# A routed expert loop with a deeper software pipeline, and ranks by a scan and two matmuls

**Profile.** The page is one execution under the profiler, slowest core; times in us unless marked ns, Lnnn a source line. Parts: engine busy times, 40 slices in busy tenths (PEclk is TensorE's granted clock), DMA queues, the critical chain, the costliest instruction groups (busy, mean ns, idle before and its releaser), DMA issues. The chain is left out here.

```text
span 352.7 us, 5248 instructions; the slowest of 8 cores (324.2 to 352.7 us)
## 1 busy us (share of the span) xinstructions
PE 287.0 (81%) x1714; PEld 194.3 (55%) x1714; DVE 185.4 (53%) x493; ACT 142.5 (40%) x317; POOL 100.1 (28%) x109
## 2 busy tenths in 40 slices
PE   7489988959788830687999999999999797987960
PEld 3366554647566620344766666676666553756650
DVE  6637552323233315488888778888831451422322
ACT  1103203323233320479657757766677301322320
POOL 9300025655646430107101102000000006464450
PEclk9788869998989985599899999999999858998995
DMA  7960101111101013002000200200000001110113
GB/s 189 330 239 21 41 7 45 39 38 38 47 30 46 30 40 109 2 0 45 16 2 2 59 2 0 62 2 1 2 2 1 31 1 37 37 46 30 39 36 92
DMA packets 6713, 16.19 MB, mean 46 GB/s; under 512 B 1760, under 2 KB 2912, under 8 KB 6688
## 3 DMA queue, kind: packets, MB, share of 16 engines
q1 hardware_dynamic: 4256, 10.88, 10.4%
q0 software_dynamic: 2432, 4.99, 4.5%
HBM read 10.75 MB, written 3.54 MB: 41 GB/s over the span
## 5 line engine op out<-in xcount | busy, mean ns | idle before, releaser
L1054 DVE TENSOR_REDUCE s_row_max<-s_bank 128x1 f32<-128x512 f32 x128 | 80.6, 683 | 14.7 <-PE s_bank L1183 14.6
L993 ACT ACTIVATE s_prob<-s_bank 128x512 f32<-128x512 f32 x128 | 69.0, 607 | 31.1 <-PE s_bank L1211 30.4
L726 PE MATMUL f_bank<-w_in,f_xt 128*128 x152 | 57.9, 507 | 15.4 <-ACT f_xt L565 12.1
L651 DVE TENSOR_TENSOR hid<-hid,f_bank 128x352 f32<-128x352 f32 x38 | 19.8, 521 | 80.5 <-PE f_bank L726 51.3
L1211 PE MATMUL s_bank<-s_q_st,k_pad 128*128 128x256 f32 x256 | 56.0, 308 | 0.8 <-ACT s_whole L980 0.6
L533 POOL DMA_INDIRECT f_x_slot<-x_rows,f_x_index x38 | 36.8, 970 | 63.1 <-DVE f_x_index L640 52.1
L1183 PE MATMUL s_bank<-k_pad,s_q_st 128*128 128x512 f32 x128 | 52.7, 426 | 1.9 <-DVE s_row_max L1054 1.5
L1211 PEld LDWEIGHTS s_bank<-s_q_st,k_pad 128*128 128x128 f32 x256 | 43.8, 192 | 18.2 <-ACT s_prob L993 8.5
L538 POOL DMA_INDIRECT y_rows<-f_y_slot,f_y_index x38 | 37.3, 981 | 44.9 <-ACT f_y_slot L579 40.4
L726 PEld LDWEIGHTS f_bank<-w_in,f_xt 128*128 128x128 f32 x152 | 27.4, 200 | 28.8 <-issue 21.5
L742 PE MATMUL f_bank<-w_out,f_hid_t 128*128 x228 | 33.4, 284 | 4.1 <-ACT f_y_slot L579 4.1
(11 more groups left out here) (135 smaller groups left out, 285.5 us busy)
## 6 DMA issues: line engine op xcount, KB each, us to landing
w_in<-in_w_in SPq DMA_DIRECT2D x4, 704.0 KB, 11.0
w_out<-in_w_out SPq DMA_DIRECT2D x2, 768.0 KB, 15.6
k_pad<-s_k_st SPq DMA_DIRECT2D x12, 128.0 KB, 2.4
f_y_in<-y_rows SPq DMA_DIRECT2D x2, 512.0 KB, 6.1
pack_b<-in_pack_b SPq DMA_DIRECT2D x1, 777.0 KB, 18.3
f_x_slot<-x_rows,f_x_index POOLq DMA_INDIRECT x38, 2.5
y_rows<-f_y_slot,f_y_index POOLq DMA_INDIRECT x38
x<-in_x SPq DMA_DIRECT2D x2, 256.0 KB, 4.5
```

The costliest lines, as they stand in the source:

```text
L726: nc.tensor.matmul(bank_of[j % 2][:, 0:HID], xt[j % 2][:], c.w_in[:, bass.ds(e, 1), n, :].rearrange("p a h -> p (a h)"), start=True, stop= ...
L993: nc.scalar.activation(prob[n % (2 * GH)][:].rearrange("p a q -> p (a q)"), e_bank(n)[:], ACT.Exp, scale=SCALE).then_inc(exp_done, 1)
L1054: nc.vector.reduce_max(row_max[u % 2][:, t, h, half:half + 1], p_s[n % RING][:], AX_X).then_inc(max_done, 1)
```

**Starting point.**

| what | value |
|---|---|
| time, median of 3 runs | 354.62 us |
| time of the profiled execution | 354.54 us |
| its span, slowest core (4) | 352.7 us |
| TensorE matmul busy | 287.0 us (81%) |
| VectorE, ScalarE, GpSimd busy | 185.4, 142.5, 100.1 us |
| gate and up matmuls (L726), 152 | 57.9 us |
| down matmuls (L742), 228 | 33.4 us |
| copy of y by ScalarE (L579), 38 | mean 277 ns |
| gather (L533), 38, issue to landing | median 2.5 us |
| `keep_warm` matmuls in the feed-forwards (L146), 28 | 21.2 us, mean 907 ns |

**Task.**

```python
x = x + attn_a(layernorm(x), ...)     # linear attention, 8 heads; x is (4, 1024, 128) f32
x = x + ffn(layernorm(x), Wg, W1, W2, W3)
x = x + attn_b(layernorm(x), ...)     # softmax attention, 16 heads of 8
x = x + ffn(layernorm(x), Wg, W1, W2, W3)

def ffn(x, Wg, W1, W2, W3):           # D = 128, H = 352, E = 8 experts, top 2
    scores = xt @ Wg.T
    topk_scores, topk_idx = jax.lax.top_k(scores, 2)
    gate = silu(jnp.einsum('td,ehd->teh', xt, W1))
    up = jnp.einsum('td,ehd->teh', xt, W2)
    y = jnp.einsum('teh,edh->ted', gate * up, W3)
    w = jnp.einsum('tke,tk->te', jax.nn.one_hot(topk_idx, 8), topk_scores)
    return jnp.einsum('te,ted->td', w, y)
```

**Patch.** In step j TensorE now multiplies tile j by gate and up, transposes the gated product of tile j - 2 and x of tile j + 2 into one PSUM bank, and multiplies tile j - 4 by the down weights. VectorE copies both transposes at once, ScalarE no longer copies x, and y has two banks. The GpSimd program is as it was. For the ranks, VectorE sums the chosen flags over the token tiles by a scan, and two matmuls take the place of T + 1; one unused matmul fewer stands ahead of the ranks and of the table; the comparison for the table takes four items in one instruction; and two buffers are set by three memsets at the start of the stage.

```diff
...
     ITEMS = T * TOP
     CODES = S + S % 2
     AHEAD = 6
-    WARM_RANK, WARM_TABLE, WARM_GATHER = 2, 2, 3
+    WARM_RANK, WARM_TABLE, WARM_GATHER = 1, 1, 3
+    PITCH = T + 2
+    GROUP = 4
+
+    XT_LEAD, HID_LAG, DOWN_LAG = 2, 2, 4
+    STEPS = range(-XT_LEAD, S + DOWN_LAG)
     with ExitStack() as ctx:
         s = Stage(nc, c, ctx, tag)
         sem = s.sem
...
         best_at = s.sb("best_at", [P, T, 8], U32)
         best_atf = s.sb("best_atf", [P, T, TOP])
         onehot = s.sb("onehot", [P, T, TOP, E])
-        chosen = s.sb("chosen", [P, T, E], F32R)
+        chosen = s.sb("chosen", [P, E, PITCH], F32R)
+        running = s.sb("running", [P, E, PITCH], F32R)
+        keep = s.sb("keep", [P, E, PITCH])
         before, ones = s.sb("before", [P, P], F32R), s.sb("ones", [P, P], F32R)
         padded_count = s.sb("padded_count", [P, E + 1])
         minus_round = s.sb("minus_round", [P, E + 1])
...
         experts_over = s.sb("experts_over", [1, S])
         expert = s.sb("expert", [1, S], I32)
         x_slot = s.sb("x_slot", [P, S, D])
-        xt = [s.sb(f"xt{u}", [P, P]) for u in range(2)]
         hid = padded.hid
-        hid_t = [s.sb(f"hid_t{u}", [P, HID_PAD]) for u in range(2)]
+        turned = [s.sb(f"turned{u}", [P, HID_PAD + P]) for u in range(3)]
         y_slot = s.sb("y_slot", [P, S, D])
         y_in = [s.sb(f"y_in{u}", [P, TOP, HALF, D]) for u in range(2)]
         silu_warm = s.sb("silu_warm", [P, 1])
 
         bank = [s.psum(f"bank{n}", [P, 512]) for n in range(8)]
         p_xnt, p_score, p_rank, p_table = bank[0:2], bank[2:4], bank[4], bank[5]
-        p_gate, p_up, p_hid, p_x, p_y = bank[0:2], bank[2:4], bank[4:6], bank[6], bank[7]
+        p_gate, p_up, p_turn, p_y = bank[0:2], bank[2:4], bank[4:6], bank[6:8]
 
...
         gathered = [sem(f"gathered{u}") for u in range(AHEAD + 2)]
...
+
+        def turns(j):
+
+            hidden, x = 0 <= j - HID_LAG < S, 0 <= j + XT_LEAD < S
+            return hidden, x
+
+        def turned_at(j):
+
+            return j + XT_LEAD + 1
 
         block = ctx.enter_context(nc.Block())
 
...
 
             nc.scalar.activation(silu_warm[:], c.ident[:, 0:1], ACT.Silu)
 
-            def copy_xt(j):
-                act.wait_ge(xt_ready, j + 1)
-                if j >= 2:
-
-                    act.wait_ge(up_ready, j - 1)
-                nc.scalar.activation(xt[j % 2][:], p_x[:, 0:P], ACT.Copy).then_inc(xt_copied, 1)
-
-            copy_xt(0)
-            for j in range(S + 2):
-                if j < S:
-                    act.wait_ge(gate_ready, j + 1)
-                    if j >= HID_RING:
-
-                        act.wait_ge(hid_t_ready, j - HID_RING + 1)
+            for j in STEPS:
+                if 0 <= j < S:
+                    act.wait_ge(both_ready, j + 1)
                     nc.scalar.activation(hid[j % HID_RING][:, 0:HID], p_gate[j % 2][:, 0:HID], ACT.Silu).then_inc(silu_done, 1)
-                if j + 1 < S:
-                    copy_xt(j + 1)
-                if j >= 2:
-                    act.wait_ge(y_ready, j - 1)
-                    nc.scalar.activation(y_slot[:, j - 2, :], p_y[:, 0:D], ACT.Copy).then_inc(y_copied, 1)
+                done = j - DOWN_LAG
+                if done >= 0:
+                    act.wait_ge(y_ready, done + 1)
+                    nc.scalar.activation(y_slot[:, done, :], p_y[done % 2][:, 0:D], ACT.Copy).then_inc(y_copied, 1)
             if next_norm is not None:
 
                 nc.scalar.activation(silu_warm[:], c.ident[:, 0:1], ACT.Sqrt)
...
 
             own.did(nc.vector.memset(minus_round[:], -ROUND))
             own.did(nc.vector.memset(padded_count[:, 0:1], ROUND))
+            own.did(nc.vector.memset(chosen[:].bitcast(F32), 0.0))
+            ones_set = own.did(nc.vector.memset(keep[:], 1.0))
+            own.wait(ones_set)
+            own.did(nc.vector.memset(keep[:, :, 0:1], 0.0))
             norm.invert(dve, own, range(HALF, T), 2)
             for t in range(HALF, T):
                 norm.apply(c.xn[:, t, :], t).then_inc(xn_ready, 1)
...
             then(nc.vector.tensor_copy(best_atf[:], best_at[:, :, 0:TOP]))
             then(nc.vector.tensor_tensor(onehot[:], c.iota.unsqueeze(1).unsqueeze(1).broadcast_to([P, T, TOP, E]),
                                          best_atf[:].unsqueeze(3).broadcast_to([P, T, TOP, E]), ALU.is_equal))
-            nc.vector.tensor_tensor(chosen[:], onehot[:, :, 0, :], onehot[:, :, 1, :], ALU.add).then_inc(chosen_ready, 1)
+            then(nc.vector.tensor_tensor(chosen[:, :, 1:T + 1].rearrange("p e t -> p t e"), onehot[:, :, 0, :], onehot[:, :, 1, :], ALU.add))
+            nc.vector.tensor_tensor_scan(running[:].rearrange("p e t -> p (e t)"), keep[:].rearrange("p e t -> p (e t)"),
+                                         chosen[:].bitcast(F32).rearrange("p e t -> p (e t)"), 0.0, ALU.mult, ALU.add).then_inc(chosen_ready, 1)
 
 
             dve.wait_ge(rank_ready, 1)
-            rank = p_rank[:, 0:(T + 1) * E].rearrange("p (t e) -> p t e", e=E)
+            rank = p_rank[:, 0:E * PITCH].rearrange("p (e t) -> p t e", e=E)
             then(nc.vector.tensor_scalar(padded_count[:, 1:], rank[:, T, :], (P - 1) / 2.0, ROUND, ALU.add, ALU.add))
             then(nc.vector.tensor_tensor_scan(bases[:], padded_count[:], minus_round[:], 0.0, ALU.add, ALU.add))
             then(nc.vector.tensor_tensor(place_of[:], rank[:, 0:T, :], bases[:, 0:E].unsqueeze(1).broadcast_to([P, T, E]), ALU.add))
...
                 slot_value[:], in_slot[:], rows.rearrange("p t k -> p (t k)").unsqueeze(2).broadcast_to([P, ITEMS, CODES]), ALU.mult))
             own.wait(own.n)
             low = minus_low[:].rearrange("p t k -> p (t k)")
-            for n in range(ITEMS):
-                nc.vector.tensor_scalar(at_row[:, n, :], c.pack_r["minus_iota"], low[:, n:n + 1], None, ALU.is_equal).then_inc(item_ready, 1)
+            for n in range(0, ITEMS, GROUP):
+                nc.vector.tensor_tensor(at_row[:, n:n + GROUP, :], c.pack_r["minus_iota"].unsqueeze(1).broadcast_to([P, GROUP, P]),
+                                        low[:, n:n + GROUP].unsqueeze(2).broadcast_to([P, GROUP, P]), ALU.is_equal).then_inc(item_ready, 1)
 
             dve.wait_ge(table_ready, 1)
             then(nc.vector.scalar_tensor_tensor(out=unused[:], in0=p_table[:, 0:CODES], scalar=0.0, in1=spare, op0=ALU.is_equal, op1=ALU.mult))
...
             then(nc.vector.tensor_reduce(experts_over[:], ended[:], axis=AX_X, op=ALU.add))
             nc.vector.tensor_copy(expert[:], experts_over[:]).then_inc(expert_ready, 1)
 
-            for j in range(S + 1):
-                if j < S:
+            for j in STEPS:
+                if 0 <= j < S:
                     dve.wait_ge(silu_done, j + 1)
-                    dve.wait_ge(up_ready, j + 1)
                     h = hid[j % HID_RING][:, 0:HID]
                     nc.vector.tensor_tensor(h, h, p_up[j % 2][:, 0:HID], ALU.mult).then_inc(mult_done, 1)
-                if j >= 1:
-                    dve.wait_ge(hid_t_ready, j)
-                    if j >= 3:
-
-                        dve.wait_ge(y_ready, j - 2)
-                    nc.vector.tensor_copy(hid_t[(j - 1) % 2][:], p_hid[(j - 1) % 2][:, 0:HID_PAD]).then_inc(hid_t_copied, 1)
+                hidden, x = turns(j)
+                if hidden or x:
+                    dve.wait_ge(turn_ready, turned_at(j))
+                    at = slice(0 if hidden else HID_PAD, HID_PAD + P if x else HID_PAD)
+                    nc.vector.tensor_copy(turned[j % 3][:, at], p_turn[j % 2][:, at]).then_inc(turn_copied, 1)
 
             for u, (lo, hi) in enumerate(HALVES):
                 dve.wait_ge(y_here[u], 16)
...
         @block.tensor
         def _(pe):
             def warm(count):
-                keep_warm(nc, p_y[:], xnt[:, 0:CHUNK], count)
+                keep_warm(nc, p_y[1][:], xnt[:, 0:CHUNK], count)
 
             for u, (lo, hi) in enumerate(HALVES):
                 for t in range(lo, hi):
...
             warm(WARM_RANK)
             pe.wait_ge(consts_ready, 2)
             pe.wait_ge(chosen_ready, 1)
-            for back in range(1, T + 1):
-                nc.tensor.matmul(p_rank[:, back * E:(T + 1) * E], ones[:], chosen[:, 0:T + 1 - back, :].rearrange("p t e -> p (t e)"),
-                                 start=back == 1, stop=False, skip_group_check=True)
-            nc.tensor.matmul(p_rank[:, 0:T * E], before[:], chosen[:].rearrange("p t e -> p (t e)"),
+            nc.tensor.matmul(p_rank[:, 0:E * PITCH], ones[:], running[:].rearrange("p e t -> p (e t)"),
+                             start=True, stop=False, skip_group_check=True)
+            nc.tensor.matmul(p_rank[:, 0:E * PITCH].rearrange("p (e t) -> p e t", e=E)[:, :, 0:T], before[:], chosen[:, :, 1:T + 1],
                              start=False, stop=True, skip_group_check=True).then_inc(rank_ready, 1)
             warm(WARM_TABLE)
             for n in range(ITEMS):
-                pe.wait_ge(item_ready, n + 1)
```

(67 more changed lines are left out.)

**Predicted.** It took both expert loops as bound by a closed loop of about 5.2 us a step instead of 2.34: 354.6 + 42 (longer loops) + 9 (lower clock) - 4 (ranks), about 402 us, 8 times in 10 between 386 and 420.

**Outcome.** The kernel now needs 18.0% more time.

The changed kernel takes 415.6 us (median of 4, 414.47 to 416.79) against 353.0 us (median of 4, 350.42 to 356.07): 1.180 times the time of before, 95% interval 1.170 to 1.190.

What follows compares the result with a forecast made beforehand.

Steps and rivals of the forecast that it cites:

- closed loop: Both expert loops, from x of tile 7: y copy, scatter, gather, transpose, down matmuls in series, about 5.2 us a step.
- the transpose of x with the down matmuls behind it: Last part of each expert-loop turn, after the gather lands: 0.11 us for the transpose, 0.67 us for the down matmuls.
- Start and drain of each loop: Both expert loops: about 9 us until y of tile 0, and 8.4 us to drain at the end.
- the loops before the change: The two expert loops of the old kernel, taken as 72 and 45 us.
- The gather itself: GpSimd's fetch of x in each expert-loop step: 2.5 us until landed.
- The lower clock: TensorE in both expert loops, idling 2.9 us a step: 0.8 us more a step, up to 19 us, half taken.
- The shorter ranks: Rank stage: fewer warm and rank matmuls, less the memsets and scan, give back about 4 us.
- The way to faster: Expert loops: gathers arrive in time, hidden halts and shorter ranks give about 334 us; faster by over 2%: chance 0.05.
- hidden halts: Expert loops: deeper pipelining would hide most halts, part of the way to faster, about 334 us.

**Why the prediction was right.**

The main cause: GpSimd runs gathers and scatters in one order, gather of tile j + 6 behind the scatter of tile j - 1, and that order was not changed when the pipeline got deeper. Result y of a tile came two steps behind its gate and up matmuls, and now comes four steps behind; x was transposed one step ahead, and is now transposed two steps ahead. What six gathers ahead had left as slack was used up, and from tile 7 on each gather waits for a y of the step just before the one that needs the gather. The step became one closed loop, 5.90 us against 2.34 us, in 16 steps of the first feed-forward and 8 of the second. Changing only the number of gathers ahead, from six to ten, took the changed kernel from 415.6 to 349.2 us; changing it from six to three in the kernel before took that one from 353.4 to 437.5 us, with steps of 5.86 us.

- **The closed loop was foreseen at 5.2 us a step at full clock; it is 5.6 us.** Copy of y, hand-over, scatter, gap and gather came as read from the old trace (0.29, 0.27, 0.98, 0.27, 2.53 us in the chain). The mis-sized term is the transpose of x with the down matmuls behind it: taken as 0.11 + 0.67 us from back-to-back rows, it measured 0.33 + 0.82 us when TensorE starts from a wait. Over 24 turns that is about 10 us too little; with the clock, which took less than foreseen, the turns were 8 us longer than predicted. Start and drain of each loop, taken as 9 and 8.4 us, measured about 10 us each, some 5 us more in the two loops. Together the loops took 114.8 and 67.2 us on the slowest core, 14 us more than the 100 and 59 us and the 9 us for the clock that were predicted. Two smaller misses nearly cancel: the ranks below, and the loops before the change, 120.7 us on their slowest core where 117 were counted.
- **The gather itself** lands 2.4 to 3.0 us after its issue after the change (2.4 to 2.5 us before), with a median of 2.5 us in both. The Trainium skill, "DMA: Bandwidth & Descriptors", section "Anatomy of one DMA — SWDGE (gpsimd) path", gives about 2.0 us fixed and bytes over 436e3 per us, an estimate of 2.15 us for 64 KB; the measured 2.5 us is longer and decides.
- **The lower clock was given 9 us; it costs at least about 7.5 us.** TensorE idles 0.8 to 3 us in each step, and its granted clock in the first loop is 0.78. With unused matmuls in the wait it was 1.00, and the kernel took 408.15 us in place of 415.6 us. The Trainium skill, "TensorE: Matmul & The Clock Gate", section "Part 1: The HAM clock gate", gives two levels, 1.2 and 2.4 GHz; the trace agrees that there are two, with groups of gate and up at 1.45 and at 2.71 us in the same loop.
- **The shorter ranks were to give back about 4 us; they give back about 2.** From the stage's first memset to the first gather, core 4: 16.1 us before and 16.5 after in the first feed-forward, 13.1 and 11.6 in the second; core 5: 17.6 and 17.1, 13.5 and 11.5.
- **The way to faster** was that the gathers arrive in time and hidden halts give about 334 us. With ten gathers ahead they do arrive in time, yet the time is 349.2 us. On core 5 ScalarE and VectorE stood still together for 4.7 and 4.1 us, and TensorE waited 5.46 us for VectorE's copy: the about 3 us between the transpose of x and the matmuls that need its copy do not cover that. What stops those engines the trace names only as another core or an unknown queue; that stays open. On core 0, without halts, TensorE's two loops became 5.6 us shorter (57.9 and 38.6 us before, 54.6 and 36.3 us with ten ahead), but the span did not: 324.2 us before, 325.1 us with ten ahead. GpSimd's last scatters, one each 1.27 us, started only 1.7 and 0.7 us earlier, and the reload of y behind them, with a median of 5.2 us from issue to landing in place of 3.5 us, took the rest. Why the reload is slower stays open.
- **Why 85 us of added waits cost the metric only about 60.** The slowest core was one of cores 4 to 7, with a median of 348.4 us against 325.9 us on cores 0 to 3. On none of cores 4 to 7 is a wait in the first loop after the change put down to what halted them before (cores 1 and 3 show one such wait each, of 1.2 and 1.9 us). That such halts now fall into waits for gathers fits this, but no run shows it. The two groups of cores now end at 411.2 and 407.9 us.

**What to carry to other kernels.**

When a loop is pipelined deeper, count for every in-order engine what its next issue stands behind: here x is wanted (gathers ahead + 1 - steps from the transpose of x to y) steps later, which was 6 + 1 - 3 = 4 and became 6 + 1 - 6 = 1. Copy, scatter and gather between them take about 4.4 us, and one such step holds only gate, up and the transposes, 1.23 + 0.33 = 1.56 us. Seven gathers ahead make it two, 1.56 + 2.34 = 3.9 us, still a little short, and the step was 2.84 us; eight would make it 6.2 us, by this estimate enough, but that was not run. Count the engine's own pace as well: GpSimd's 2.57 us for a gather and a scatter is more than TensorE's 2.29 us a step, which the lead hides only in a short loop; no longer one was run. A term of such a closed loop is to be taken from rows that start out of a wait, since back-to-back rows of a pipelined engine leave out the latency of the first one. And a halt is hidden only by slack longer than itself: look at the longest one, and at the cores that have none.

**What the runs showed of the hardware that was not expected.**

- Not all cores halt: with the same program, waits of up to 5.8 us on ScalarE and VectorE for a releaser that the trace does not name were seen in the first loop on cores 4 to 7 and on none of cores 0 to 3, in the kernel before and with ten gathers ahead. The time of the kernel before comes from the cores with halts: its last down matmul of the first loop starts at 110.4 us on core 0 and at 127.0 us on core 4.
- A transpose and six down matmuls take 0.78 us in a running stream and 1.15 us behind a wait at the higher clock.
- A wait of about 3 us in a step of 5.6 us did not lower the clock when 2.6 us of it were filled with unused matmuls, and filling it gained only 7.5 us, since the loop still went through GpSimd and DMA, and TensorE, filled up, was itself busy for about as long.
- On core 0 a gather and a scatter took GpSimd 2.57 us together (0.96 to 0.99 us each and 0.30 us behind each), with nothing to wait for, and a scatter alone 1.27 us.
